# Cross attentions and levels turn x a quarter later, the first experts' last sum goes to another bank, and two slots of the schedule change their order

## The edit

In the cross attentions TensorE's `turn_x` moves from the end of quarter 1 to the start of quarter 2 and the route from quarter 2 to the start of quarter 3; ScalarE's move of the turned x and DVE's move of the logits follow. The last turn of the levels moves from quarter 2 to quarter 3. In one slot of the schedule cross0 stands ahead of experts0, in another experts1 stands ahead of cross1. The second half of choosing the gates runs with expert step 1 of a layer's first tile and no longer with step 0. The sums of a layer's last expert step (15) go to the first half of bank 1, without the wait for the DVE sum of a step before, and the next user of bank 1 behind the first experts waits for their last DVE sum.

```diff
--- before.py
+++ after.py
@@ -56,7 +56,7 @@
     (("rope", 6), ("cross0", 2), ("geometry", 6), ("split0", 1)),
     (("cross0", 3), ("experts0", -1)),
     (("experts0", 0), ("cross0", 4), ("split0", 2), ("split0", 3), ("geometry", 8)),
-    (("experts0", 1), ("cross0", 5), ("levels", -2), ("values0", 0), ("geometry", 9)),
+    (("cross0", 5), ("experts0", 1), ("levels", -2), ("values0", 0), ("geometry", 9)),
     (("experts0", 2), ("levels", -1), ("cross1", -3), ("geometry", 10)),
     (("experts0", 3), ("geometry", 11), ("levels", 0)),
     (("levels", 1), ("cross1", -2)),
@@ -66,7 +66,7 @@
     (("cross1", 1), ("split1", 1)),
     (("cross1", 2), ("split1", 2)),
     (("cross1", 3), ("experts1", -1), ("split1", 3)),
-    (("cross1", 4), ("experts1", 0)),
+    (("experts1", 0), ("cross1", 4)),
     (("cross1", 5), ("experts1", 1)),
     (("experts1", 2),),
     (("experts1", 3),),
@@ -1052,6 +1052,10 @@
                 claim(pe, before, *((7 if boxes else 3,), (6,), (), ())[g])
                 if boxes and g == 1:
                     fold_value_bias()
+            if g == 2 and older:
+                turn_x(b - 2)
+            if g == 3 and older:
+                tail.route(pe, b - 2)
             if now and g % 2 == 0:
                 scores(b, g)
             if now and boxes and g % 2 == 1:
@@ -1060,16 +1064,12 @@
                 project(b + 1, g - 1, (1,))
             if last and g % 2 == 0:
                 weigh_values(b - 1, g // 2)
-            if g == 2 and older:
-                tail.route(pe, b - 2)
             if g >= 2 and now:
                 turn_probs(b, g - 2)
             elif g < 2 and last:
                 turn_probs(b - 1, g + 2)
             if k + 1 < NB:
                 project(b + 1, g, (0,) if boxes else (0, 1))
-            if g == 1 and older:
-                turn_x(b - 2)
             if g == 3 and last:
                 project_out(b - 1)
         return quarter
@@ -1184,6 +1184,8 @@
                 elif last and g == 0:
                     normalise_probs(b - 1, 3)
 
+            if g == 3 and older:
+                tail.move_logits(v, b - 2)
             if not boxes:
                 normalise_previous()
             if now and g % 2 == 0:
@@ -1195,8 +1197,6 @@
                 empty(b + 1, g - 1)
             if g == 1 and older:
                 tail.normalise(v, b - 2)
-            if g == 2 and older:
-                tail.move_logits(v, b - 2)
             if boxes:
                 normalise_previous()
             if boxes and (k, g) == (1, 2):
@@ -1278,6 +1278,8 @@
                 if boxes:
                     empty(B0, g, 1)
                 return
+            if g == 2 and older:
+                tail.move_xT(act, b - 2, bank_t[:, 0:S])
             if now and boxes:
                 exponentials(b, g)
             if g >= 2 and now:
@@ -1290,8 +1292,6 @@
                 empty(b + 1, g)
             if last and boxes and g % 2 == 0:
                 move_context(b - 1, g // 2)
-            if g == 1 and older:
-                tail.move_xT(act, b - 2, bank_t[:, 0:S])
         return quarter
 
     def gpsimd(pool):
@@ -1430,7 +1430,7 @@
         bank_h, at_y = core.bank[0:2], (3, 5) if top2 else (7,)
         STEPS = E * HALVES
         before = core.take_banks(2 + 3 * layer, bank0=(self.s_a, FC * STEPS * (layer + 1)),
-                                 bank1=(self.s_a, FC * STEPS * (layer + 1)),
+                                 bank1=(self.s_acc, STEPS) if layer == 0 else (self.s_a, FC * STEPS * 2),
                                  **{f"bank{n}": (self.s_acc, STEPS * (layer + 1)) for n in at_y})
 
         def step_of(k, g):
@@ -1449,6 +1449,9 @@
             return bank_h[c // 2][:, (c % 2) * TB:(c % 2 + 1) * TB]
 
         def y_half(i):
+            if i == STEPS - 1:
+
+                return bank_h[1][:, 0:TB]
             return core.bank[at_y[i % len(at_y)]][:, (i % 2) * TB:(i % 2 + 1) * TB]
 
         def tensor(pe):
@@ -1473,7 +1476,7 @@
                 e = i % E
                 pe.wait_ge(self.s_a, FC * (i + 1))
 
-                if i >= len(at_y):
+                if i >= len(at_y) and i != STEPS - 1:
                     pe.wait_ge(self.s_acc, i + 1 - len(at_y))
                 for t in range(HB):
                     for c in range(FC):
@@ -1651,7 +1654,7 @@
                         low(tile + 1)
                         choose(tile + 1, 0)
                     return
-                if first:
+                if i % STEPS == 1:
                     choose(tile, 1)
                 if e == E - 1 and not last:
                     low(tile + 1)
@@ -1906,7 +1909,7 @@
                     turn_x(k - 2)
                 elif g == 1:
                     project_out(k - 1)
-                elif g == 2:
+                elif g == 3:
                     turn_x(k - 1)
                 return
             if g == 0:
```

## The computation

```python
x = layernorm(x + rotary_attention(x))            # 16 heads of 8, 4 groups of keys and values
x = layernorm(x + cross_attention(x, ctx))        # 16 heads of 64
x = layernorm(x + top1_experts(x))                # 8 experts, 128 -> 512 -> 128, gelu
x = layernorm(x + hierarchical_attention(x))      # blocks of 16, summed levels, 16 heads of 64
x = layernorm(x + box_cross_attention(x, ctx, boxes))   # softmax(log(clip(relu(emb @ Wg.T + bg), 1e-6)) + q @ k.T / 8) @ v
x = layernorm(x + top2_experts(x))                # the same shapes, relu

def experts(x, router_w, router_b, w1, b1, w2, b2):
    gates = gate(x @ router_w + router_b)         # zero but for the chosen expert or experts
    return sum(gates[:, e:e+1] * (act(x @ w1[e] + b1[e]) @ w2[e] + b2[e]) for e in range(8))
```

## Baseline

| | |
|---|---|
| time, median of 3 runs | 415.91 us (415.15 to 415.98) |
| profiled execution, its own time | 414.81 us |
| its span, slowest core (core 2) | 413.0 us; the cores span 406.3 to 413.0 us |
| mean granted TensorE clock of the cores | 0.938 to 0.965 |
| PE busy | 359.3 us, 87% of the span |
| weight load busy | 312.6 us, 76% |
| DVE busy | 282.6 us, 68% |
| ACT busy | 215.2 us, 52% |
| POOL busy | 66.0 us, 16% |
| chain that ended last | PE 58%, DVE 27%, ACT 6%, issue 5% |

### Profiler output for the unedited kernel

How to read it: one execution, slowest core, us unless ns; L and a number is a source line. 1 busy time by engine, 2 the same in 40 slices (tenths; PEclk the granted TensorE clock), 3 DMA queues, 4 the chain that set the end, 5 groups by cost and what they waited for, 6 DMA issues and landing times.

```text
span 413.0 us, 9323 instructions; the slowest of 8 cores (406.3 to 413.0 us)
## 1 busy us (share of the span) xinstructions
PE 359.3 (87%) x3627; PEld 312.6 (76%) x3627; DVE 282.6 (68%) x751; ACT 215.2 (52%) x573; POOL 66.0 (16%) x106
## 2 busy tenths in 40 slices
PE   7799998878699798998897988888998885989994
PEld 3356577666498797998796977777887785989994
DVE  3688667978556758949597999364677788134634
ACT  2577575657585366568551327252746553344641
POOL 0000310302004420411122224020012120000000
PEclk9999998999889989999897799698999998799998
DMA  7970000013500400000594000005730000000000
GB/s 195 324 188 1 2 0 2 1 53 64 169 5 2 152 2 1 2 3 2 206 262 97 2 3 2 2 2 120 187 103 2 1 2 2 0 2 2 13 2 13
DMA packets 20795, 22.62 MB, mean 55 GB/s; under 512 B 3216, under 2 KB 15760, under 8 KB 20752
## 3 DMA queue, kind: packets, MB, share of 16 engines
q1 hardware_dynamic: 20752, 22.03, 18.8%
HBM read 19.66 MB, written 2.36 MB: 53 GB/s over the span
## 4 chain that ended last, share of the span: by engine, by line
PE 58%; DVE 27%; ACT 6%; issue 5%; POOL 1%; DMA 1%; SPq 0%; POOLq 0%; DVEq 0%; ACTq 0%
PE bank L1480 12%; PE bank L936 5%; PE bank L981 4%; ACT probs_mem L1251 4%; PE bank L960 3%; PE bank L1467 3%; PE bank L1468 3%; PE bank L1469 3%; PE bank L1006 3%; PE bank L1845 3%; PE bank L991 2%; DVE levels_probsT L2094 2%; PE bank L1864 2%; PE bank L570 2%; PE bank L1017 2%
## 5 line engine op out<-in xcount | busy, mean ns | idle before, releaser
L1480 PE MATMUL bank<-experts_w,experts_hidden 128*128 128x128 f32 x512 | 65.3, 283 | 2.7 <-DVE experts_acc L1624 2.4
L1533 ACT ACTIVATE experts_hidden<-bank,experts_b 128x256 f32<-128x256 f32 x128 | 50.3, 475 | 31.1 <-PE bank L1469 30.8
L1480 PEld LDWEIGHTS bank<-experts_w,experts_hidden 128*128 128x128 f32 x512 | 62.4, 199 | 3.2 <-issue 2.6
L1624 DVE SCALAR_TENSOR_TENSOR experts_acc<-bank,experts_gates,experts_acc 128x128 f32<-128x128 f32 x64 | 19.5, 347 | 49.3 <-PE bank L1480 48.3
L1467 PE MATMUL bank<-experts_x_high,experts_w_high 128*128 128x256 f32 x128 | 39.6, 309 | 2.0 <-ACT experts_hidden L1533 0.9
L1237 ACT ACTIVATE ctx_mem<-bank 128x512 f32<-128x512 f32 x32 | 19.3, 602 | 34.4 <-PE bank L991 34.4
L1468 PE MATMUL bank<-experts_x_low,experts_w_high 128*128 128x256 f32 x128 | 36.8, 288 | 0.0
L1469 PE MATMUL bank<-experts_x_high,experts_w_low 128*128 128x256 f32 x128 | 36.8, 287 | 0.0
L1467 PEld LDWEIGHTS bank<-experts_x_high,experts_w_high 128*128 128x128 f32 x128 | 25.2, 197 | 3.1 <-issue 3.0
L991 PE MATMUL bank<-ident,probs_mem 128*128 128x128 f32 x128 | 21.2, 290 | 5.5 <-DVE probs_mem L1129 4.0
L1418 POOL TENSOR_TENSOR experts_w_low<-experts_w,experts_w_high 128x1024 fp32r<-128x1024 f32 x8 | 19.0, 2378 | 43.3 <-ACT experts_w_high L1410 43.3
(11 more groups left out here) (257 smaller groups left out, 807.7 us busy)
## 6 DMA issues: line engine op xcount, KB each, us to landing
experts_w<-in_f_w SPq DMA_DIRECT2D x8, 512.0 KB, 5.9
experts_w<-in_f_w SPq DMA_DIRECT2D x16, 256.0 KB, 5.5
box_features<-late_mem SPq DMA_DIRECT2D x2, 1024.0 KB, 4.7
cross_feats<-box_features SPq DMA_DIRECT2D x16, 128.0 KB, 5.1
experts_b<-in_f_b SPq DMA_DIRECT2D x2, 512.0 KB, 7.9
att_wq<-in_x_wq SPq DMA_DIRECT2D x1, 512.0 KB, 6.6
att_wk<-in_x_wk SPq DMA_DIRECT2D x1, 512.0 KB, 7.3
att_wv<-in_x_wv SPq DMA_DIRECT2D x1, 512.0 KB, 8.5
```

The costliest lines, as they stand in the source:

```text
L1480: mm = pe.matmul(y_half(i)[:, t * D:(t + 1) * D], self.hid[:, i % 2, c, t * S:(t + 1) * S], self.w2[:, e, c, :], start=(c == 0), stop=(c = ...
L1533: act.activation(self.hid[:, i % 2, c, :], hidden_chunk(c), func, bias=self.b1[:, layer, e, c:c + 1]).then_inc(self.s_a, 1)
```

## Forecast, written ahead of the run

TensorE was taken to bound both expert stages, standing still where it waits for the vector engine; 5.6 + 5 + 2.5 = 13.1 us, cut to about 10.5 us, gave 405.4 us, range 400.5 to 411.0.

## Timing with the edit

Run time went down by 2.3%.

| | before | changed |
|---|---|---|
| time, median | 415.53 us (414.95 to 415.98, 4 runs) | 405.75 us (404.80 to 406.64, 4 runs) |
| ratio | | 0.9765, 95% interval 0.9735 to 0.9795 |
| span of the slowest core in the profiled execution | 413.0 us | 404.5 us |
| PE busy | 359.3 us | 356.9 us |
| DVE busy | 282.6 us | 287.7 us |

The kernel is 9.8 us faster.

A forecast was written before the change was run, and what follows sets the result against it.

The forecast's parts named there:

- The waits for x that share a slot with experts, and the levels' last one, shrink: Other TensorE waits for x, 9.6 us in all: those sharing a slot with experts and the levels' last shrink, 5 us.
- Where the cross attention is alone on TensorE: Slots without experts: end of quarter 1 and start of quarter 2 are the same place in TensorE's order, so waits stay.
- The second experts' entry gains 5.6 us: Products of steps 0 and 1 fill TensorE's waits: 4.3 us of waits plus 1.3 us of slow products, 5.6 us.
- The last sum in another bank is worth 2.5 us: End of first experts: the 2.4 us wait for bank 7 goes, products may get 1.5 us faster; 2.5 us counts.
- The vector engine takes some back: Vector engine, nearly full between first experts and levels, takes some of the 13.1 us back; about 10.5 us kept.
- The strongest way to the slower side: Waits at quarter 3 and step 0: six cross steps losing 2.5 us each, 15 us, kernel near 418 us; slower 0.04.

## Afterwards

### Why the prediction came out near, and where it was wrong

The kernel took 405.75 us where 405.4 us was forecast. The main cause of the gain of 9.8 us is that TensorE turns x later, so that it no longer stands still in program order for a vector engine that has not written x: with the later turns alone (levels, cross attentions, and the one order of cross0 and experts0 that I took them to need) and nothing else of the change, the kernel took 405.96 us, ratio 0.9767 to the kernel before, where the whole change has 0.9765. The new bank, the new order at the second experts and the later gates add nothing to that beyond the intervals. The Trainium skill's PSUM — Partial Sum Buffer, Engine vs sequencer instructions, says that matmuls start and complete in program order; the trace agrees, as TensorE stood 1.71 us for x at 280 us with box products behind it that ran in that time once the turn had been moved.

- *The waits for x that share a slot with experts, and the levels' last one, shrink: 5 us.* Right, and a little small: 0.61, 2.49 and 1.05 us in slots shared with experts and 1.71 us in the levels went, 5.86 us. Up to the first box product the kernel gained 2.25 us (3.1 us of waits for x went there, and on four of eight cores 3.4 us of half clock behind the one of 2.49 us; 2.6 us of waits for the logits and 1.5 us for a bank came), and this gain goes when the cross attentions' quarters are put back (+2.85 us). The levels' turn gave 3.65 us, shown by moving it alone: 412.17 us, ratio 0.9901. I had counted its wait (1.71 us) and not what came behind it: 3.9 us at a granted clock of 0.56, with eight box products in 1.92 us, which take 1.06 us at full clock. On the one core where the clock stayed full behind the same wait, the wait cost 2.0 us and not 3.6 us.
- *Where the cross attention is alone on TensorE the end of quarter 1 and the start of quarter 2 are one place.* Right: the 1.97 us wait for x at 108 us is there, with the same length, in both kernels.
- *The second experts' entry gains 5.6 us because their products stand ahead of the drain: 4.3 us of waits and 1.3 us of slow products.* The size was near (5.0 us), the cause wrong. With the second experts behind the cross attention again in that slot and all else changed, the ratio to the kernel before is 0.9768, and the stage from the last box product to the end of the second experts grew by 1.9 us only. The later turns alone shorten this stage by 3.95 us (67.90 to 63.95 us), and the new order with the later gates but old quarters by 3.7 us (to 64.20 us): the two ways fill the same hole, and together they give 5.0 us. The step that failed is that I read the two waits (2.87 and 1.45 us) and the slow products as one sum that the order takes away. The terms were off as well, both ways. TensorE's waits in this stage went from 5.37 us (2.87, 1.45 and 1.05 us, the last counted with the other waits for x) to 3.17 us (0.89 us for the low part of x, 1.54 us for the last exponentials' weights, 0.74 us for the logits), and the half clock behind the second wait cost 2.8 us (5.5 us at 0.50), not 1.3 us: 2.2 and 2.8 us are the 5.0 us. Where the turns are later and the old order stays, the 2.86 us wait stays; the half clock behind it is then 3.4 us long (1.7 us of loss) on seven of eight cores, and absent on the eighth.
- *The last sum in another bank is worth 2.5 us.* Wrong: with the old bank and all else changed the ratio is 0.9728 (0.9673 to 0.9784), where the whole change has 0.9765; a worth of 2.5 us would have made it 0.9825. The step that failed is that I let the 2.4 us wait for the old bank vanish and did not price the wait of the new one's next user. The last of the first experts' second-matrix products does come 3.4 us sooner, counted from the first of them. But the levels' weighting of the values, the next user of the new bank, now waits for the vector engine's last sum, 2.0 us, and behind it the granted clock is 0.50 or 0.51 on all eight cores from 204 to 210 us. An earlier start there is spent in any case: with the old bank the levels' last input is turned 3 us sooner and the first box product comes at the same time (259.15 against 259.25 us), behind waits for which the profile names nothing (they sum to 1.2 to 3.4 us a core, 2.8 us on the median core, against 0.9 us in the changed kernel) and a half-clock stretch at about 222 us. These waits end 1.25 to 1.68 us after a transfer of the instruction queue in all 54 cases of the eight kernels' traces, so TensorE most likely waits for its instructions; no run tests it.
- *The vector engine takes some back: 13.1 us of sum cut to 10.5 us.* This cut is why the total came out well, and it was a guess: 405.4 us beside the measured 405.75 us is luck in that part. What it covered was mostly the bank's 2.5 us, and no run shows a loss spread over the vector engine.
- *The strongest way to the slower side, waits for the route's logits and for the low part of x.* Both exist: 3.3 us in three places for the logits, and for the low part of x 0.89 us that is new (another 1.7 us stands on six of eight cores of the kernel before too). Together they are 4.2 us, where 15 us had been reckoned for the slower side.

The place of the gates (their second half runs with expert step 1 and no longer with step 0) is a piece that the forecast mentioned and did not price. Put back alone it costs 2.8 us (408.75 us, ratio 0.9832), because with the new order the vector engine then reaches the last exponentials late and TensorE waits 3.4 us for them in place of 1.5 us. It is no gain of its own: without the new order and without the later gates the kernel is as fast (405.96 us).

### What to carry to other kernels

Where an engine waits in program order for a small result that nobody needs soon, move the instruction behind work that is ready; one such move, two lines long, gave 3.65 us of a 416 us kernel. Price a wait on TensorE with the stretch of low clock behind it, and ask, when two waits stand close together, whether taking away one of them is enough. Do not add the gains of two moves that fill the same hole, and when a sum or a result is moved to another buffer look for the wait that the buffer's next user inherits.

### What the runs showed of the hardware

- A wait of TensorE of 1.71 us was followed by 3.9 us at a granted clock of 0.56 on the slowest core, and by about 3.4 us at 0.50 on seven of eight, and the new one of 2.0 us by about 13.6 us at 0.50 on all eight (199.4 to 213.0 us on the slowest), though TensorE was busy for 13.60 of the 13.60 us. The Trainium skill's TensorE: Matmul & The Clock Gate, What's actually happening, describes a gate between 1.2 and 2.4 GHz that follows how busy the engine has been; the two levels agree with these rows, while 13.6 busy microseconds at the lower one do not follow from it, and the measurement decides.
- The same wait does not cost each core the same. The 2.4 us wait for the bank at about 197 us was followed by 0.50 for 17 us on four cores of the kernel before and for 3.4 us on the other four; with the turns alone the wait stayed and from 198 to 210 us all eight cores showed 1.00. There the 2.85 us wait at the second experts' entry stayed too, and from 332 to 374 us four of the eight cores showed 1.00 throughout, and the others 0.72 to 0.96 in one or two stretches of six microseconds; that is 1.6 us of the stage (63.2 against 64.8 us).
- Waits of TensorE of up to 4.1 us, for which the profile names nothing, stand between 205 and 235 us in all the kernels, and each ends 1.25 to 1.68 us after a transfer of the instruction queue has ended.
- A gain ahead of the levels did not carry to their end: with the last sum in its old bank, 3 us of lead over the changed kernel at the levels' last input (about 206 us) had become 0.1 us at the first box product.
